# Two transformer layers on one core: six probability buffers instead of four, one shared low part of queries, and a new order around centring, output and query products

### What does this kernel compute?

```python
# layer 0
q, k, v = x @ Wq.T + bq, ctx @ Wk.T + bk, ctx @ Wv.T + bv
a = softmax(where(mask, -inf, q @ k.T / 4)) @ v          # by head
x = layernorm(x + a @ Wo.T + bo, gamma, beta)
# layer 1
q, k, v = x @ Wq.T + bq, ctx @ Wk.T + bk, ctx @ Wv.T + bv
a = softmax(causal(q @ k.T / 4)) @ v
y = layernorm(a + x, ln_g, ln_b)
out = gelu(y @ W1.T + b1) @ W2.T + b2 + y                # W1: 1024 x 256
```

### Which lines change?

`NPB` goes from 4 to 6, and the two layers share one `q_lo`. The score pair 5 moves ahead of the first `values`. The reciprocal of the denominators moves behind exponential 5. The second half of `tn`'s query product moves ahead of the last `values` of layer 1. `ty`'s query product is woven into layer 0's attention only where there is a `tv`. Centring follows the last two feed-forward groups. On VectorE the second output half precedes layer 1's reciprocal of the deviation.

```diff
-        q_lo = [sb(f"q{l}_lo", [P, KC, TOK], F32R) for l in range(2)]
+        q_lo = [sb("q_lo", [P, KC, TOK], F32R)] * 2
-        NPB = 4
+        NPB = 6
...
 # TensorE, attention()
-                if l == 0:
-                    scores_pair(0, t, 0)
-                    scores_pair(0, t, 1)
-                    if ty is not None:
-                        q1_half(ty, 0, 0, tx)
...
-                    scores_pair(1, t, 4)
+                woven = l == 0 and ty is not None and tv is not None
+                scores_pair(l, t, 0)
+                if l == 1 and tx is not None:
+                    out_proj_half(tx, 0, 0)
+                scores_pair(l, t, 1)
+                if woven:
+                    q1_half(ty, 0, 0, tx)
...
+                scores_pair(l, t, 4)
+                scores_pair(l, t, 5)
...
                 values(l, t, 0)
-                scores_pair(l, t, 5)
+                scores_pair(l, t, 6)
+                if woven:
+                    q1_half(ty, 1, 0, tx)
                 if l == 1 and tn is not None:
                     q0_half(tn, 0, 0)
-                scores_pair(l, t, 6)
-                if l == 0 and ty is not None:
-                    q1_half(ty, 1, 0, tx)
+                scores_pair(l, t, 7)
+                if woven:
+                    q1_half(ty, 1, 1, tx)
+                elif l == 0 and ty is not None:
+                    q1(ty, 0, tx)
                 if l == 1 and tn is not None:
                     q0_half(tn, 0, 1)
-                scores_pair(l, t, 7)
-                if l == 0 and ty is not None:
-                    q1_half(ty, 1, 1, tx)
-                if l == 1 and tn is not None:
-                    q0_half(tn, 1, 0)
+                    q0(tn, 1)
...
                 values(l, t, 1)
+                if l == 0 and ty is not None and not woven:
+                    q1(ty, 1, tx)
...
 # TensorE, step()
-                centre_x(tx, ty)
                 if tv is not None:
                     w1(tv, FG - 2, tx, ty)
                     w1(tv, FG - 1, tx, ty)
+                centre_x(tx, ty)
...
 # ScalarE
+                user = p + NPB if p + NPB < PAIRS else p
                 if p >= NPB:
                     wait(act, pv_ready[l], t.count(PAIRS, p - NPB + 1))
                 elif l == 0:
-                    wait(act, pv_ready[1], t.count(PAIRS, p + 1 - NPB - PAIRS))
+                    wait(act, pv_ready[1], t.count(PAIRS, user + 1 - 2 * PAIRS))
...
-                    if p == PPC:
+                    if p == PPC + 1:
                         reciprocals(0, tx, 0, tx)
+                    if p == PPC and ty is not None and tv is None:
+                        normal_hi(0, ty)
...
 # VectorE
                 maximum(0, tx, 3)
+                if ty is not None and tv is None:
+                    inverse_deviation(0, ty)
+                    normal(0, ty)
                 if ty is not None:
                     normal_lo(0, ty)
+                if to is not None:
+                    output(to, 1, ty)
                 if tv is not None:
                     inverse_deviation(1, tv)
...
                     normal(1, tv)
-                if to is not None:
-                    output(to, 1, ty)
...
+                if ty is not None:
+                    wait(dve, stacked[1], ty.count(16 * N_STACK, 16 * N_STACK))
                 wait(dve, att_hi_ready, tx.count(1, 1))
                 dve.tensor_tensor(att_lo[:], att[:], f(att_hi[:]), ALU.subtract).then_inc(att_lo_ready, 1)
```

More of the change, by code:

```diff
@@ L641, in attention @@
             def attention(l, t, tn, tx, ty, tv, to):
-                if l == 0:
-                    scores_pair(0, t, 0)
-                    scores_pair(0, t, 1)
-                    if ty is not None:
-                        q1_half(ty, 0, 0, tx)
[L648 to L665, removed]
-                    scores_pair(1, t, 4)
+                woven = l == 0 and ty is not None and tv is not None
[5 more added lines that the diff above has]
+                    q1_half(ty, 0, 0, tx)
+                if l == 1 and tx is not None:
+                    out_proj_half(tx, 0, 1)
+                scores_pair(l, t, 2)
+                if l == 1 and tx is not None:
+                    out_proj_half(tx, 1, 0)
+                scores_pair(l, t, 3)
+                if woven:
+                    q1_half(ty, 0, 1, tx)
+                if l == 1 and tx is not None:
+                    out_proj_half(tx, 1, 1)
+                scores_pair(l, t, 4)
+                scores_pair(l, t, 5)
                 if t.half == 0:
@@ L845, in step @@
                         q0(tn, 0)
-                        q0_half(tn, 1, 0)
-                    q0_half(tn, 1, 1)
+                        q0(tn, 1)
             pe.wait_ge(loaded["wv0"], 16)
@@ L940, in exponential @@
                 elif l == 0:
-                    wait(act, pv_ready[1], t.count(PAIRS, p + 1 - NPB - PAIRS))
+                    wait(act, pv_ready[1], t.count(PAIRS, user + 1 - 2 * PAIRS))
                 elif tx is not None:
-                    wait(act, pv_ready[0], tx.count(PAIRS, p + 1 - NPB + PAIRS))
+                    wait(act, pv_ready[0], tx.count(PAIRS, user + 1))
                 else:
-                    wait(act, pv_ready[1], t.count(PAIRS, p + 1 - NPB))
+                    wait(act, pv_ready[1], t.count(PAIRS, user + 1 - PAIRS))
                 act.activation(probs[:, p % NPB, :], psS[:, p % 2, :], ACT.Exp, scale=SCALE).then_inc(pr_ready[l], 1)
@@ L980, in step @@
                     deviation(0, ty)
-                    if tx is None or tv is None:
+                    if tx is None:
                         normal_hi(0, ty)
@@ L1058, in step @@
                         copy_sum(1)
-                        if ty is not None:
-                            reciprocals(1, ty, 0, tx)
+                    if p == PPC + 1 and ty is not None:
+                        reciprocals(1, ty, 0, tx)
                 act.wait_ge(c0_copied, tx.count(KC, KC))
@@ L1241, in step @@
                     key_lo(1, psF)
-                if ty is not None and tv is None:
-                    inverse_deviation(0, ty)
-                if ty is not None:
+                if tv is not None:
                     normal(0, ty)
@@ L1249, in step @@
                 maximum(0, tx, 3)
+                if ty is not None and tv is None:
+                    inverse_deviation(0, ty)
+                    normal(0, ty)
                 if ty is not None:
                     normal_lo(0, ty)
+                if to is not None:
+                    output(to, 1, ty)
                 if tv is not None:
                     inverse_deviation(1, tv)
-                if tv is not None:
                     if to is not None:
```

### What did one profiled run look like?

The page is one execution under the profiler, slowest core; times in us unless marked ns, Lnnn a source line. Parts: engine busy times, 40 slices in busy tenths (PEclk is TensorE's granted clock), DMA queues, the critical chain, the costliest instruction groups (busy, mean ns, idle before and its releaser), DMA issues.

```text
span 602.5 us, 7016 instructions
## 1 busy us (share of the span) xinstructions
PE 517.8 (86%) x2288; PEld 334.5 (56%) x2288; DVE 324.0 (54%) x395; ACT 326.3 (54%) x479; POOL 198.3 (33%) x161
## 2 busy tenths in 40 slices
PE   2987769777898989898989899998899897868997
PEld 1644634433474647565665566564756483634776
DVE  1513572537751967187717862596439651775230
ACT  1336135262678367734964486646763676336661
POOL 5311200132055314451363317510734062101843
PEclk9998688696999999999999999999999998989999
DMA  8760061404040605050404241232214130050000
GB/s 267 216 159 0 1 148 24 105 17 125 1 107 2 155 36 119 3 141 36 106 2 99 73 114 23 65 94 69 56 24 112 37 90 0 1 141 1 1 36 35
DMA packets 38529, 42.75 MB, mean 71 GB/s; under 512 B 17764, under 2 KB 21350, under 8 KB 38503
## 3 DMA queue, kind: packets, MB, share of 16 engines
q1 hardware_dynamic: 36244, 41.89, 27.2%
q10 hardware_dynamic: 2258, 0.54, 0.4%
HBM read 11.74 MB, written 5.24 MB: 28 GB/s over the span
## 4 chain that ended last, share of the span: by engine, by line
PE 42%; issue 20%; DVE 11%; POOL 11%; ACT 10%; DMA 2%; SPq 1%; ACTq 1%; POOLq 0%; DVEq 0%
PE psP L457 4%; PE psP L459 4%; PE psP L458 4%; ACT probs L946 3%; PE psS L581 3%; POOL h_lo L1356 3%; PE psS L610 2%; POOL zsum L1345 2%; DVE zsum L1175 2%; DVE mx L1154 2%; PE psP L626 2%; DVE sqsum L1175 2%; PE psF L626 2%; PE psF L703 2%; PE psF L629 2%
## 5 line engine op out<-in xcount | busy, mean ns | idle before, releaser
L1356 POOL TENSOR_TENSOR h_lo<-h_f,h_hi 128x512 fp32r<-128x512 f32 x64 | 86.8, 1367 | 183.3 <-ACT h_hi L928 182.1
L946 ACT ACTIVATE probs<-psS 128x512 f32<-128x512 f32 x128 | 72.1, 594 | 76.2 <-PE psP L629 40.7
L1154 DVE TENSOR_REDUCE mx<-psS 128x8 f32<-128x512 f32 x128 | 82.0, 680 | 24.3 <-PE psS L583 12.7
L1162 DVE TENSOR_TENSOR rden<-psP,rinv 128x512 f32<-128x512 f32 x16 | 11.1, 691 | 135.9 <-ACT rinv L962 135.9
L610 PE MATMUL psS<-qs,ks 128*128 128x512 f32 x128 | 58.5, 460 | 25.0 <-ACT probs L946 19.5
L581 PE MATMUL psS<-kb_hi,q_hi 128*128 128x512 f32 x128 | 59.8, 501 | 10.3 <-DVE mx L1154 10.1
L610 PEld LDWEIGHTS psS<-qs,ks 128*128 128x128 f32 x128 | 24.8, 195 | 57.9 <-ACT probs L946 35.9
L926 ACT ACTIVATE h_f<-psP,b1f 128x512 f32<-128x512 f32 x64 | 43.9, 686 | 21.9 <-PE psP L459 18.9
L457 PE MATMUL psP<-n_hi,w_hi 128*128 128x512 f32 x128 | 51.6, 403 | 1.7 <-DVE n_lo L1184 1.1
L458 PE MATMUL psP<-n_lo,w_hi 128*128 128x512 f32 x128 | 50.0, 391 | 0.0
L459 PE MATMUL psP<-n_hi,w_lo 128*128 128x512 f32 x128 | 49.9, 390 | 0.0
(11 more groups left out here) (154 smaller groups left out, 1105.0 us busy)
## 6 DMA issues: line engine op xcount, KB each, us to landing
qs<-q_hi SPq DMA_DIRECT2D x128, 128.0 KB, 2.3
qs<-q_lo SPq DMA_DIRECT2D x64, 128.0 KB, 2.4
x_raw<-in_xT SPq DMA_DIRECT2D x8, 512.0 KB, 4.0
outT<-res SPq DMA_DIRECT2D x16, 256.0 KB, 2.1
raw_w<-in_w1T SPq DMA_DIRECT2D x1, 1024.0 KB, 9.6
raw_w<-in_w2T SPq DMA_DIRECT2D x1, 1024.0 KB, 10.9
ks<-kt_hi_scratch SPq DMA_DIRECT2D x32, 32.0 KB, 1.9
raw_wk<-in_wkT SPq DMA_DIRECT2D x2, 256.0 KB, 4.8
```

Of the source, the lines that this page charges most:

```text
L946: act.activation(probs[:, p % NPB, :], psS[:, p % 2, :], ACT.Exp, scale=SCALE).then_inc(pr_ready[l], 1)
L1154: dve.tensor_reduce(mx[l][:, i, c * HC:(c + 1) * HC], psS[:, c, :].rearrange("p (h k) -> p h k", k=KEYS), AXX, ALU.max).then_inc(mx_ready[ ...
L1356: pool.tensor_tensor(h_lo[:, g, :], h_f[:, g % NHF, :], f(h_hi[:, g, :]), ALU.subtract).then_inc(h_lo_ready, 1)
```

### How long did it take before?

| what | value |
|---|---|
| median of three runs | 607.17 us (604.66 to 607.45) |
| the profiled execution, its own time | 604.6 us |
| its span | 602.5 us |
| TensorE matmul busy | 517.8 us, 86% |
| VectorE busy | 324.0 us, 54% |
| ScalarE busy | 326.3 us, 54% |
| GpSimd busy | 198.3 us, 33% |
| mean granted TensorE clock | 0.946 |
| chain that ended last | TensorE 42%, issue 20%, VectorE 11%, GpSimd 11%, ScalarE 10% |

### What was expected?

TensorE, busy 86% of the span, was taken to set the time. Saving 3.4 us in each of five full steps, 3 in the one before and about zero in filling and draining makes 20 us: 587 us, range 579 to 599.

### Did it help?

The edit saved 4.9% of the run time.

| what | before | after |
|---|---|---|
| median (lowest to highest) | 607.31 us (604.66 to 607.94, 4 runs) | 575.83 us (573.96 to 578.78, 4 runs) |
| the profiled execution, its own time | 604.6 us | 576.2 us |
| its span | 602.5 us | 574.1 us |
| TensorE matmul busy | 517.8 us | 510.6 us |
| mean granted TensorE clock | 0.946 | 0.955 |

The ratio after to before is 0.9508, 95% interval 0.9451 to 0.9566. The medians differ by 31.5 us and the two traces by 28.4 us; the profiled run of before was the quickest of its four.

A forecast was written before the change was run, and what follows sets the result against it.

The forecast's parts named there:

- the filling and draining steps: Steps where the query product is no longer woven in; gain put at about zero, apart from the step before the full ones.
- the full steps: Five steady steps, each forecast to save net 3.1 to 3.9 us, say 3.4 us.
- Layer 0's attention: Output sum ahead of the reciprocal and six buffers cut TensorE's idle time; credited 1.4 of 2.2 us a step.
- The chain behind the first values: Layer 0: two reciprocal passes, exponentials 6 and 7 and a cast, about 4 us against TensorE's 2.3 us of work.
- Layer 1's attention: Centring last ends GELUs and table load about 2 us earlier; six buffers take most other waits; credited 2.4 us.
- The move of the half query product: Layer 1: three matmuls no longer fill time after the last values, so the mean's matmul waits 0.7 us longer.
- The three terms: Per step: layer 0 credit 1.4 us, layer 1 credit 2.4 us, against 0.7 us longer wait of the mean's matmul.
- the step before the five full ones: The one step ahead of the five full steps, forecast to save 3 us.
- The strongest way to slower: Output sum makes VectorE wait for TensorE, feed-forward groups wait some 2 us a step beyond savings: 615 us; slower 0.07.

### Why the forecast of the direction was right and its size was not

The prediction was 587 us with a range of 579 to 599, and the kernel took 575.8 us. What it named as the source was the source. The step that failed is the one that put the filling and draining steps at about zero: the first two steps saved 1.65 and 2.82 us. Besides it, the full steps were put at 3.4 us each and saved 4.1 us on average.

The main cause of the outcome is the six probability buffers with the order that goes with them (score pair 5 ahead of the first values, reciprocals behind exponential 5). With that part alone in the old kernel the time fell from 606.8 to 586.1 us. With four buffers, exponential 4 could not start before the first value matmuls had ended: ScalarE waited 40.7 us in 16 such waits, and TensorE 19.5 us for exponentials. With all of the change the second wait is 0.7 us and the first is gone; what ScalarE still waits for those matmuls, ahead of the reciprocals, is 16.2 us in 16 waits. No run had six buffers without the new order, or the shared low part of the queries alone, so how this part divides is open.

In the five full steps the granted clock was 1.00 in every trace, and there the parts add up. The buffers alone took 11.33 us off the 315.19 us of the old kernel. Putting centring back ahead of the last feed-forward groups cost 7.22 us, and putting the output sum back behind the reciprocal cost 4.38 us; putting the half query product back behind the last values gained 2.45 us. That makes 20.48 us, and the change saved 20.47 us.

- Layer 0's attention was credited with 1.4 us of 2.2 us idle. Measured 1.7 to 1.8 us, about half from the output sum's new place (0.81 us when it was put back) and half from the buffers (0.89 us when they came alone). The chain behind the first values was priced at about 4 us; the last values start 5.4 us after the first, of which the first batch is 1.9 us, so it is 3.5 us.
- Layer 1's attention was credited with 2.4 us. From its first score pair to its last denominators it took 12.68 us and takes 10.72 us, with 0.69 us more work in it: 2.65 us. The idle column had 2.40 us as the ceiling. It understates, as a matmul just behind a wait is shown busy for 0.50 us and the next ones for 0.39 us. The mechanism, late GELUs behind centring and then a late exponential, was the right one: with centring alone put back the kernel took 584.9 us, and the 2.34 us and the 1.53 us wait were back.
- The move of the half query product was charged 0.7 us a step, as a longer wait of the mean's matmul. The price is right (0.67 us, by the run that put the half back), the place was wrong: the stretch behind the last values is set almost alone by VectorE's queue and did not grow (20.59 us before, 20.36 after). The matmuls cost their own length ahead of the values.
- The three terms give 3.1 us a step, yet 3.4 us was taken, in a range up to 3.9 us; no term stands behind the difference. The step of 62.87 us saved 3.64 us. The last full step has no following tile, so it pays nothing for the query product: 5.05 us.
- The filling and draining steps were put at about zero, and the step before the five full ones at 3 us. Putting the filling steps ahead of that one at zero is the step that failed: the three filling steps saved 1.65, 2.82 and 4.52 us in the traces, and the last of these is near its 3 us once the clock is allowed for (below). In the second, VectorE no longer runs a 3.34 us reciprocal and a 1.22 us normalisation between two maxima for which TensorE stood 4.38 us. That move stood in the diff and was not priced. With it alone undone the kernel took 577.9 us, and this step was 1.5 us longer. What saved the rest of the 2.82 us was not taken apart.

In sum: 20.5 us in the five full steps where 17 were forecast, and 9.0 us in the filling ones where 3 were, less 1.1 us at the end, is the 28.4 us between the traces. Not all of it is the change. The first turn of the maxima came at 37.42 us before and 36.66 us after, and it came anywhere from 36.66 to 39.10 us in five kernels with the same order up to it, so 0.8 us of the first filling step is scatter. A stretch of the third filling step took 23.16 us at a granted clock of 0.71 and 21.11 us at 0.84 (the mean of the clock's two levels, 1.2 and 2.4 GHz). The higher clock there did not come of the change: with centring or the output sum put back, which leaves the order up to the end of this stretch as it is in the kernel after, the stretch took 22.51 and 22.68 us, both at 0.70. So about 1.5 us of it is clock. The 1.1 us lost at the end is clock too: the last stretch took 53.52 us at 1.00 and 54.89 us at 0.97, and with the output sum alone put back 53.50 us at 0.99. Without all this the third filling step saved the 3 us that were forecast, and the first two about 3.7 us where nothing was.

At the low level of the clock matmuls of 512 columns start about 0.43 us apart in these traces, at the high level about 0.23 us. The Trainium skill, in "TensorE: Matmul & The Clock Gate", section "Wait — 56ns, not 53.3ns?", gives for 512 columns a matmul every 426.7 ns at 1.2 GHz and every 215.7 ns at 2.4 GHz. The traces agree at the low level and are somewhat slower at the high one, where the measured figure counts.

The other 3 us between the medians (31.5 us) and the traces (28.4 us) are mostly the spread of the old kernel, whose profiled run was its quickest.

The strongest way to slower, that the output sum would hold up VectorE, did not come: it waited 0.26 us for the sum's operand, and the sum ended ahead of the reciprocal.

The whole change is not the best mixture of its parts. The kernel with all of it but the half query product took 570.5 us (ratio to the kernel before 0.9417, interval 0.9368 to 0.9467), 5.4 us less than the full change. Of the 7.5 us between the spans of the two traces, 4.0 us are the query product; 3.5 us lie in the draining part, at a higher granted clock.

### What carries over to other kernels?

Where a pipeline of score, exponential and value batches shares buffers, ask which exponential must wait for the first value batch: here two more buffers, with the order that goes with them, let two more exponentials run ahead of the end of that batch, which was worth 11.3 of the 20.5 us that the full steps saved. Before moving work into or out of a stretch, find which engine's queue sets that stretch: here three matmuls were free in one that VectorE set, and cost 0.67 us, their full length, ahead of the operation that starts VectorE. Price the filling steps of a pipeline by themselves, since their orders can change where those of the full steps do not. And compare two kernels first in the part where the granted clock is the same in both traces.

### What did the runs show of the hardware that was not expected?

- The busy and idle columns are not a sharp measure of what waits cost: layer 0's attention became 1.83 us shorter where TensorE's idle time fell by 1.25 us (2.21 to 0.96), and layer 1's 1.96 us shorter with 0.69 us more work in it, 2.65 us, where the idle time fell by 2.37 us (2.40 to 0.03).
- A switch of ScalarE's tables took 1.28 us and no more: in the kernel after the cast before it ended at 292.20 us, the load ran from 292.22 us, and the next exponential began at 293.51 us. The Trainium skill, in "ScalarE: Activation LUTs", section "What ACT_TABLE_LOAD costs", counts about 1283 ns for the load and about 1380 ns more for a drain; the load agrees, the drain does not show here.
- Windows of the same work in the draining part took 26.28, 26.00 and 24.55 us at granted clocks of 0.89, 0.93 and 1.00, so some 2 us of any difference between two single traces of this kernel can be clock.
- The same holds for whole executions. In 23 further ones of the kernel before, the mean granted clock lay between 0.949 and 0.935 and the time followed it: 601.5 to 603.6 us in the eight at 0.949, 604.3 to 606.5 us in the seven at 0.943, 608.0 to 608.8 us in the three at 0.938 and 609.75 us in the one at 0.935.
